# Gate sums of a GRU in six PSUM banks, and its states turned to tokens by DMA

## The edit

The sums of reset, hn and update of a step get a bank each (three banks for even steps, three for odd ones). The products with W_hh are made in three sweeps of 128 columns, each with its semaphore, in place of one of 256 (hn and reset) and one of 128 (update); in "change" and "last" steps the order is reset, update, hn, else reset, hn, update. GpSimd keeps every full state of a pass (`states`), and from t = 2 to 38 makes it only when VectorE has written the next input. The states become tokens by 44 DMAs of SyncE from `states` to `htok`, with no transpose by TensorE and no copy by ScalarE; the factor 1/H goes into the square and into 1/rms, by one more GpSimd operation. The banks of the input products and of the feed-forward part are moved, and the last `shift` no longer waits for the copy of the transposed rounded tokens.

```diff
-        of_gates = psum[:, 0:4 * OW].rearrange("p (b g n) -> p b g n", b=2, g=4)
-        x_bank, rows_bank, cand_bank = bank[4:7], bank[5:7], bank[4]
+        of_gates = psum[:, 0:6 * OW].rearrange("p (b g n) -> p b g n", b=2, g=3)
+        cand_bank = bank[6]
...
+            for t in range(LAST, MAIN):
+                sp.wait_ge(h_full, t + 1)
+                for j, column, row, n in SPANS[place(t)]:
+                    for part in range(KC):
+                        sp.dma_start(*rows_of(place(t), j, column, row, n, part)).then_inc(ffn.rows_in[j], 16)
...
-            def whole_state(t):
+            def whole_state(t, behind):
 
                 pool.wait_ge(new_done, t + 1)
                 pool.wait_ge(old_done, t + 1)
-                pool.tensor_tensor(hcur[:, t % 2, :], share_new[:, t % 2, :], share_old[:, :], ALU.add)\
+                if behind:
+
+                    pool.wait_ge(flat_done, main_count.inputs(t + 1))
+                pool.tensor_tensor(states[:, place(t), :], share_new[:, t % 2, :], share_old[:, :], ALU.add)\
                     .then_inc(h_full, 1)
...
-                whole_state(t)
+                whole_state(t, BLIND <= t + 1 < LAST)
...
-                pe.matmul(all_sums(t)[:, HN:UPDATE, :], by[:, :], gates[:, s, 0:2 * P], start=True, stop=False,
-                          skip_group_check=True)
-                pe.matmul(sums(t, UPDATE), by[:, :], gates[:, s, quarter(UPDATE)], start=True, stop=False,
-                          skip_group_check=True)
+                for gate in (RESET, HN, UPDATE):
+                    pe.matmul(sums(t, gate), by[:, :], gates[:, s, quarter(gate)], start=True, stop=False,
+                              skip_group_check=True)
...
-                    first_products(t, change_hi[:, t % RING, :], whh_hi).then_inc(first_ps, 1)
-                    update_products(t, change_hi[:, t % RING, :], whh_hi).then_inc(update_ps, 1)
+                    products(t, RESET, change_hi[:, t % RING, :], whh_hi).then_inc(reset_ps, 1)
+                    if differs(mode):
+
+                        products(t, UPDATE, change_hi[:, t % RING, :], whh_hi).then_inc(update_ps, 1)
+                        products(t, HN, change_hi[:, t % RING, :], whh_hi).then_inc(hn_ps, 1)
+                    else:
+                        products(t, HN, change_hi[:, t % RING, :], whh_hi).then_inc(hn_ps, 1)
+                        products(t, UPDATE, change_hi[:, t % RING, :], whh_hi).then_inc(update_ps, 1)
...
-                if t > LAST:
-                    turn_rows(t - 1, main_count)
...
             transpose_rounded(ffn, 0)
-
-            pe.wait_ge(ffn.xqT_sb, 1)
             shift(MAIN, carry_h)
...
-                transpose_tokens(S, 1)
...
-                act.activation(htok[j], bank[TOK_BANK[j]][:, :], ACT.Identity, scale=INV_H).then_inc(S.tok_sb, 1)
-                act.wait_ge(S.tok_sb, j + 1)
-                act.activation(scr[:, j, :], htok[j], ACT.Square, accum_out=st[:, j, 0:1]).then_inc(S.ss_done, 1)
+                act.wait_ge(S.rows_in[j], 16 * ROW_LOADS[j])
+                act.activation(scr[:, j, :], htok[j], ACT.Square, scale=INV_H, accum_out=st[:, j, 0:1])\
+                    .then_inc(S.ss_done, 1)
...
                 dve.wait_ge(reset_done, t + 1)
+                if mode != "blind":
+                    dve.wait_ge(hn_ps, c.inputs(t))
```

More of the change, by code:

```diff
@@ L32, in __init__ @@
     def __init__(self, sem, suffix):
-        (self.tok_ps, self.tok_sb, self.xg_a, self.xg_b, self.ss_done, self.rs_chain, self.rs_done,
+        self.rows_in = [sem(f"rows_in{j}" + suffix) for j in range(2)]
+        (self.xg_a, self.xg_b, self.ss_done, self.rs_chain, self.rs_done,
          self.xmax_done, self.q_chain, self.xs_done, self.xy_done, self.xq_done, self.xqT_ps, self.xqT_sb,
@@ L39, in __init__ @@
             sem(n + suffix) for n in (
-             "tok_ps", "tok_sb", "xg_a", "xg_b", "ss_done", "rs_chain", "rs_done", "xmax_done", "q_chain",
+             "xg_a", "xg_b", "ss_done", "rs_chain", "rs_done", "xmax_done", "q_chain",
              "xs_done", "xy_done", "xq_done", "xqT_ps", "xqT_sb", "a_ps", "b_ps", "silu_done", "hh_done",
@@ L142, in gru_ffn_program @@
         share_new = sb("share_new", [P, 2, P], F32)
-        hcur = sb("hcur", [P, 2, P], F32)
+        states = sb("states", [P, STEPS, P], F32)
         starts = sb("starts", [P, 2, P], F32)
@@ L149, in gru_ffn_program @@
         carry_head, keep_head, move_head = (turn_rows_by[:, i, :] for i in range(3))
-        left_at = sb("left_at", [P, P], F32)
-        hist = sb("hist", [P, NBLK, KC, P], F32)
         identf = sb("identf", [P, P], F32)
@@ L206, in all_sums @@
         def all_sums(t):
-            first = t // 2 % 2 * P
-            return of_gates[:, t % 2, 0:3, first:first + P]
+            first = t // 2 % 4 * P
+            return of_gates[:, t % 2, :, first:first + P]
         def sums(t, gate):
@@ L239, in gru_ffn_program @@
                              "wtanh_done", "wq_done"))
-        STEP_NAMES = ("first_ps", "update_ps", "turned_ps", "reset_done", "update_done", "cand_done", "inner_a", "inner_done",
+        STEP_NAMES = ("reset_ps", "hn_ps", "update_ps", "reset_done", "update_done", "cand_done", "inner_a", "inner_done",
                       "keep_done", "new_done", "flat_done", "change_done", "change_a", "low_done", "old_done",
-                      "less_done", "h_full", "base_kept", "gates_kept", "hist_done", "shift_ps", "start_done")
+                      "less_done", "h_full", "base_kept", "gates_kept", "shift_ps", "start_done")
         STEP_SEMS = [sem(n) for n in STEP_NAMES]
-        (first_ps, update_ps, turned_ps, reset_done, update_done, cand_done, inner_a, inner_done, keep_done, new_done, flat_done,
-         change_done, change_a, low_done, old_done, less_done, h_full, base_kept, gates_kept, hist_done, shift_ps,
+        (reset_ps, hn_ps, update_ps, reset_done, update_done, cand_done, inner_a, inner_done, keep_done, new_done, flat_done,
+         change_done, change_a, low_done, old_done, less_done, h_full, base_kept, gates_kept, shift_ps,
          start_done) = STEP_SEMS
@@ L304, in x_home @@
         def x_home(i):
-            return bank[i] if i < AHEAD - 1 else x_bank[0] if i == AHEAD - 1 else x_bank[1 + i % 2]
+            return bank[{AHEAD - 1: 0, AHEAD: AHEAD - 2, AHEAD + 1: 7}.get(i, i)]
         def x_before(i):
-            return i - 1 if i > AHEAD - 1 else (5 if i == AHEAD - 1 else 0)
+            return {AHEAD - 1: 1, AHEAD: AHEAD - 1}.get(i, 0)
         def x_part(t, late_part):
@@ L352, in tanh_pieces @@
             return pieces([t0 + 1 for t0 in MEAN], t)
-        TOK_BANK, XQ_BANK, HIDDEN_BANK, DOWN_BANK = (7, 0), (7, 1), (2, 3), (0, 1)
+        XQ_BANK, HIDDEN_BANK, DOWN_BANK = (0, 3), (6, 7), (0, 3)
+        GATE_BANK, UP_BANK = (1, 4), (2, 5)
         LAST_N = NBLK * NOC - 1
@@ L359, in piece, with rows_of @@
             return slice(m * PIECE, (m + 1) * PIECE)
+        def rows_of(s, j, column, row, n, part):
+            return (htok[j][column:column + n, quarter(part)],
+                    states[part * CHUNKS + row:part * CHUNKS + row + n, s, :])
+        ROW_LOADS = [KC * sum(j == block_of for here in SPANS for block_of, _, _, _ in here) for j in range(NBLK)]
         block = ctx.enter_context(nc.Block())
@@ L487, in inv_rms @@
                     .then_inc(done, 1)
+                if width == 0:
+                    pool.wait_ge(done, 2 * j + 1)
+                    pool.tensor_tensor(st[:, j, dst + 2:dst + 3], st[:, j, dst + 2:dst + 3], INV_H, ALU.mult)\
+                        .then_inc(done, 1)
             def token_gains(S, j):
                 pool.wait_ge(g_in, 48)
-                pool.wait_ge(S.tok_sb, j + 1)
+                pool.wait_ge(S.rows_in[j], 16 * ROW_LOADS[j])
                 pool.tensor_tensor(xg[j][:, 1, :], htok[j], g2r, ALU.mult).then_inc(S.xg_b, 1)
@@ L519, in _ @@
                 else:
-                    share_of_old(t, starts[:, (t + SKIPPED) // STEPS % 2, :] if s == 0 else hcur[:, (t - 1) % 2, :])
+                    share_of_old(t, starts[:, (t + SKIPPED) // STEPS % 2, :] if s == 0 else states[:, s - 1, :])
                 if t + 1 < MAIN and differs(kind(t + 1)):
                     less_base(t, place(t + 1) == 0, place(t + 1), main_count.stored(t + 1 - STEPS))
-                whole_state(t)
+                whole_state(t, BLIND <= t + 1 < LAST)
                 if t == BLIND - 1:
@@ L550, in _ @@
                         for s in range(STEPS):
-                            share_of_old(s, starts[:, 0, :] if s == 0 else hcur[:, (s - 1) % 2, :])
+                            share_of_old(s, starts[:, 0, :] if s == 0 else states[:, s - 1, :])
                             if s + 1 < STEPS:
                                 less_base(s, False, s + 1)
-                            whole_state(s)
+                            whole_state(s, False)
                             if s + 1 < STEPS:
@@ L557, in _ @@
```

(70 more changed lines are left out.)

## The program it belongs to

```python
def cell(h, x):                       # 512 steps in sequence, h has 512 values, 4 rows
    gi = x @ W_ih + b_ih
    gh = h @ W_hh + b_hh
    r = sigmoid(i_r + h_r)
    z = sigmoid(i_z + h_z)
    n = tanh(i_n + r * h_n)
    return (1.0 - z) * n + z * h
hs = scan(cell, cond, x)              # x: [4, 512, 512]
q(v, g) = act_quant(rmsnorm(v, g))    # 8-bit rounding by the largest value of a token
hid = silu(q(hs, g1) @ ternary(w1).T) * (q(hs, g2) @ ternary(w2).T)    # hidden 2048
out = x + q(hid, g3) @ ternary(w3).T
```

## The kernel as it stood

| | |
|---|---|
| time, median of 3 runs | 253.24 us (253.18 to 253.61) |
| profiled execution: its own time, its span | 252.9 us, 251.0 us |
| busy share of the span: TensorE, VectorE, ScalarE, GpSimd | 68%, 67%, 59%, 42% |
| chain that ended last: VectorE, GpSimd, TensorE, "issue", ScalarE | 28%, 20%, 20%, 15%, 9% |
| costliest groups of instructions: L1071, `change_flat` | 27 instructions of 538 ns mean, 14.5 us busy |

### Profiler output for the unedited kernel

One profiled execution on the slowest core, in us unless ns is written; L12 is line 12 of the kernel. 1 busy time (PEld: TensorE's weight loads), 2 busy tenths in 40 slices (PEclk: granted clock), 3 DMA queues, 4 the chain that ended last, 5 costly groups with the idle time before them and its releaser, 6 DMA issues.

```text
span 251.0 us, 7979 instructions; the slowest of 8 cores (245.8 to 251.0 us)
## 1 busy us (share of the span) xinstructions
PE 171.6 (68%) x3232; PEld 115.6 (46%) x3232; DVE 169.1 (67%) x476; ACT 148.1 (59%) x397; POOL 104.9 (42%) x222
## 2 busy tenths in 40 slices
PE   0099987695687887776776677685347617976790
PEld 0034334344466665665655566574336414333250
DVE  0004376788668887887878888658656764889941
ACT  2003655477677777876567787446677744768710
POOL 0001123444244435555555555346883811566200
PEclk9999999999999999999999999799997775999798
DMA  5999999200000255310004547100000000000011
GB/s 121 302 336 328 347 332 232 93 4 0 4 3 3 97 201 206 99 81 3 3 9 166 170 170 206 51 3 3 1 3 1 3 0 0 0 0 5 0 42 50
DMA packets 6586, 23.06 MB, mean 92 GB/s; under 512 B 512, under 2 KB 1416, under 8 KB 5392
## 3 DMA queue, kind: packets, MB, share of 16 engines
q1 hardware_dynamic: 6080, 22.15, 27.3%
q10 hardware_dynamic: 464, 0.35, 0.6%
HBM read 21.98 MB, written 0.52 MB: 90 GB/s over the span
## 4 chain that ended last, share of the span: by engine, by line
DVE 28%; POOL 20%; PE 20%; issue 15%; ACT 9%; DMA 4%; POOLq 0%; DVEq 0%; SPq 0%; ACTq 0%
PE banks L628 5%; PE banks L586 5%; DMA stage<-w_ih 4%; DVE change_flat L1071 4%; POOL room_a L425 4%; POOL share_old L415 4%; PE banks L695 4%; DVE change_hi L1075 3%; POOL hcur L432 3%; DVE share_new L1056 3%; POOL base L442 2%; DVE banks L1048 2%; DVE banks L1043 2%; DVE whh_lo L1118 2%; DVE inner L1048 2%
## 5 line engine op out<-in xcount | busy, mean ns | idle before, releaser
L628 PE MATMUL banks<-whh_hi,change_hi 128*32 128x256 f16 x752 | 30.2, 281 | 46.3 <-DVE change_hi L1075 44.8
L628 PEld LDWEIGHTS banks<-whh_hi,change_hi 128*32 128x32 f16 x752 | 16.1, 97 | 58.9 <-DVE change_hi L1075 56.6
L415 POOL TENSOR_TENSOR share_old<-update,hcur 128x128 f32<-128x128 f32 x45 | 20.8, 462 | 52.0 <-ACT update L850 49.7
L586 PE MATMUL banks<-stage 128*32 128x384 f32 x320 | 30.2, 517 | 12.5 <-DMA stage<-w_ih 12.5
L848 ACT ACTIVATE reset<-banks 128x128 f32<-128x128 f32 x47 | 12.9, 276 | 42.5 <-PE banks L628 42.5
L975 ACT ACTIVATE raw<-raw,at 128x512 f32<-128x512 f32 x48 | 31.7, 710 | 0.0
L432 POOL TENSOR_TENSOR hcur<-share_new,share_old 128x128 f32<-128x128 f32 x50 | 24.3, 486 | 15.8 <-DVE share_new L1056 14.8
L968 ACT ACTIVATE scr<-raw 128x512 f32<-128x512 f32 x38 | 23.3, 618 | 0.0
L586 PEld LDWEIGHTS banks<-stage 128*32 128x32 f32 x320 | 11.0, 115 | 26.1 <-issue 25.0
L611 PE MATMUL banks<-gates,identf 128*128 128x256 f32 x60 | 22.5, 459 | 0.0
L1131 DVE TENSOR_SCALAR stage<-raw 128x512 bf16<-128x512 f32 x48 | 21.2, 442 | 0.0
(11 more groups left out here) (163 smaller groups left out, 370.7 us busy)
## 6 DMA issues: line engine op xcount, KB each, us to landing
raw<-w SPq DMA_DIRECT2D x12, 1024.0 KB, 6.5
stage<-w_ih SPq DMA_DIRECT2D x4, 768.0 KB, 13.9
stage<-w_hh SPq DMA_DIRECT2D x3, 768.0 KB, 18.7
gains<-g SPq DMA_DIRECT2D x1, 1024.0 KB, 27.5
stage<-w_hh SPq DMA_DIRECT2D x2, 384.0 KB, 20.4
stage<-x_t SPq DMA_DIRECT2D x1, 640.0 KB, 7.8
gains<-g SPq DMA_DIRECT2D x2, 256.0 KB, 26.4
stage<-x_res SPq DMA_DIRECT2D x1, 512.0 KB, 9.8
```

The lines of the kernel that those rows point to most:

```text
L415: pool.tensor_tensor(share_old[:, :], update, before, ALU.mult).then_inc(old_done, 1)
L586: return pe.matmul(x_home(i)[tile(j), P:], xT[:, k, tile(place(i))], wih[:, k, j, :], start=(k == 0), stop=(k == KC - 1), skip_group_check ...
L628: last = pe.matmul(all_sums(t)[tile(j), HN:UPDATE, :], state[:, tile(k)], w[:, k, j, 0:2 * P], start=False, stop=False, skip_group_check=True)
```

## Measured

Slower: a run takes 2.4% more time than it did.

The changed kernel takes 259.96 us (median; 257.4 to 261.37) against 253.21 us before; the ratio of the comparison is 1.0245, with an interval of 1.0181 to 1.031. The forecast was 243 us. One of the four executions of the changed kernel, the one of 261.37 us, was in a slower state of the chip; the ratio leaves it out, and the median of the other three is 259.28 us.

A forecast was written before the change was run, and what follows sets the result against it. The prediction took the loop of a step from engine to engine as the bound, with no engine full. Gains of 5.6 + 1 + 1.7 + 2.5 = 10.8 us, some lost as engines fill, gave 243 us, range 238.5 to 247.5.

The forecast's parts named there:

- Three sweeps keep TensorE about as long as two.: On TensorE, three sweeps of 128 columns take about as long as 256 plus 128; the first ends after 0.40 us, not 0.62.
- The forecast's own way to a slower kernel: Sweeps bound by weight loads at 0.4 us each, TensorE filled in 30 steps, DMAs late: 255 us; chance of slower 0.05.
- The full state behind the next input gives 5.6 us in 20 change steps.: In change steps, VectorE's next input takes 0.29 us instead of 0.58, with GpSimd's full state moved into its idle time: 5.6 us.
- 1 us in the last pass.: In the last pass the order of next input and full state stays open, so only 1 us is counted.
- 1.7 us in coarse and base steps by the earlier reset.: In 17 coarse and base steps reset comes 0.22 us earlier; half counted, 0.1 us a step, for 1.7 us.
- 2.5 us behind the last step.: Behind the last step, block 1's gains start at 210, not 213.17; TensorE's products then bind, leaving 2.5 us of 3.

## Afterwards

### Why the prediction was wrong

The forecast was 243 us, the changed kernel takes 259.96 us, 6.75 us more than before.

**The main cause, which the forecast left out, is the supply of TensorE's instructions.** Three sweeps of 16 matmuls a step in place of two, and three matmul calls in place of two for the gates, make 1,308 more matmuls (3,232 to 4,540), each with a weight load. The program comes in 16 KB blocks of 256 instructions by DMA, and in the base and change steps, while the 1 MB loads of w2 and w3 (weights of the feed-forward part) run, TensorE comes to the end of a block before the next is there: it stands still in the middle of a sweep, 5 to 10 times a core, for 13.2 us in all (0.4 us before). With the loads of w2 and w3 cut to 8 KB the changed kernel took 247.67 us; the same cut was worth 1.65 us to the kernel before (1.4 to 3.4 by its interval). With nothing but 1,262 tiny matmuls added, the kernel before took 263.83 us against 253.45. In all runs the pauses stand whole multiples of 128 matmuls apart and end 1.2 to 1.6 us after a 16 KB instruction packet. At one block in step 19, the last base step, that packet started 3.30 us after the block before was begun, against 1.08 us with small loads, while the packet itself took as long (0.99 and 1.09 us). The kernel before has late packets too (4.44 us at one block), but there a block lasts about 6.5 us, in the changed kernel 3.5 to 3.9 us without a pause. The clock adds to it: behind a pause of 2.44 us the granted clock was 0.50 (1.2 GHz) for 7.5 us. What makes the packets start late beside the loads stays open.

The Trainium skill, "Runtime: NRT & Kernel Launch", section "Instruction fetch mechanics", says that the instruction memory is refilled in blocks of 16 KiB, 256 instructions, by the sequencer's own DMA queue. By that, the traces agree: 36 and 26 blocks, and 128 pairs between two pauses. The same section calls the cost of crossing a block mostly hidden; here it cost 13.2 us a core, and the measurement decides.

**"Three sweeps keep TensorE about as long as two."** Right for the engine's work: high and low parts of a step start 0.69 us apart (91.06 to 91.75) with three sweeps, 0.67 us with two (107.34 to 108.01 in the kernel before). The step that failed is the one drawn from it, that 40% more matmuls therefore cost nothing (the forecast added no cost for them): columns were counted, instructions not. The forecast's own way to a slower kernel had its time at 255 us, but by another mechanism, sweeps bound at 0.4 us each and late tokens; the usual change step grew shorter (3.32 us before, 2.95 to 3.03 us after), and the stage behind the last step did not grow (49.9 to 49.0).

**"The full state behind the next input gives 5.6 us in 20 change steps."** The mechanism was right: the next input fell from 0.58 to 0.29 us. The size was not: with this order alone the old kernel took 250.8 us, 2.65 us less. The forecast took the 0.58 us of one row for all change steps, where their mean was 0.53, and counted the whole gain in every one of the 20, while the steps of 3.58 us gained some 0.05 to 0.1 and those of 3.69 us nothing. The change steps gave 3.8 us in the profiled execution, the coarse steps lost 0.6 us (half of it three steps of 3.35 in place of 3.25), which the forecast did not have, and pauses in step 38 on four cores took some of the rest. Of the contention the Trainium skill, "SBUF — State Buffer", section "Who interferes with whom", says that the pair of ports that VectorE and GpSimd share is an exclusive lock; an operation of VectorE with two SBUF inputs meets a GpSimd operation that reads SBUF there. The 0.29 and 0.58 us of such an addition, started 0.04 us ahead of GpSimd's and 0.02 us behind it, agree in that it is held up, but not in a lock to the end: GpSimd's ends at 106.79 and VectorE's at 106.94, which leaves 0.15 us for what takes 0.29 alone (GpSimd's spans are rough). GpSimd's addition of the coarse step, second by 0.04 us, is the slow one there, 0.56 us against 0.45:

```profile
62.36 0.56 POOL L432 TENSOR_TENSOR hcur<-share_new,share_old 128x128 f32<-128x128 f32 x1 [0.41 <-DVE share_new L1056]
```

**"1 us in the last pass."** 0.2 us (34.7 to 34.5). There the order was left open, and an input that starts behind GpSimd's addition is still slow (0.47 us at 202.21 on core 4, GpSimd at 202.07).

**"1.7 us in coarse and base steps by the earlier reset."** About 1.0 us. The base pass gave 0.6 us with small loads (30.3 to 29.7): its steps went from 2.96 to 2.83 and 2.93 us. The coarse pass, on cores where its third step was a short one, took 29.4 us before, 29.7 with the later full state alone and 29.3 in the changed kernel, so the sweeps gave 0.4 us there, nearly all in its last step (3.76 to 3.38), and the later full state took 0.3 of it back. Under the full loads pauses made the base pass 2.7 us longer.

**"2.5 us behind the last step."** 0.9 us (49.9 to 49.0). The forecast allowed an estimated 2.3 us for the DMAs, which no row of the kernel before gives; on core 4 it took 4.1 us from the full state to the tokens, since SyncE needs 0.68 us to issue each of the last rows. The chain of core 4 of the changed kernel (start, duration, what):

```profile
208.71 0.47 POOL states L447
209.19 0.68 SPq L399
209.87 0.04 issue
209.91 0.68 SPq L399
210.59 0.04 issue
210.63 0.68 SPq L399
211.31 0.06 issue
211.37 1.89 DMA room_a<-states
213.25 0.02 issue
213.29 0.09 issue
213.39 1.77 POOL raw L513
```

Summed, what was forecast as 10.8 us is worth 6.7 us in mean span where the loads are small (249.1 to 242.4), part of which the small loads bring to the old kernel too (0.7 us). By the times of the kernels it is 4.1 us (251.8 to 247.67, both with small loads). So even with most of the pauses gone the forecast was 5 to 6 us too good, each term too large.

### What to carry to other kernels

Where an engine runs tens of tiny instructions in a row, count them as well as their columns: a split that leaves its busy time alone can exhaust the instruction blocks. What counts is how long a block of 128 matmuls with their weight loads lasts: 6.5 us hid most of the delay of the next block here, 3.5 to 3.9 us did not. The loss shows as single long steps beside large DMA loads, with idle time that ends in "issue", a multiple of 128 matmuls apart. Look at the longest steps, not the usual one. A DMA that replaces an on-chip transpose is priced by its issues one behind the other plus the landing, and an addition moved behind another engine's is worth it only where that other engine is really held up.

### What the runs showed of the hardware that was not expected

- TensorE stood still for up to 4.4 us (core 7, at 111.88) in the middle of a sweep, for its own program. The kernel before came close to this: it had one pause of 0.5 to 1.3 us on each of four cores, all at the same matmul of TensorE's program (at 157.9 to 159.6).
- TensorE goes on 1.2 to 1.6 us after the packet with its instructions has ended, in all 122 pauses, with large loads or small.
- 1,262 matmuls of 4 columns with their weight loads left the usual steps unchanged (33 of them took 0.38 us at 100.25) and yet cost 10.4 us (7.6 us in mean span), while the blocks they added are 0.16 MB.
- A core-by-core difference comes with it: the sum of the pauses of one execution ran from 9.8 to 16.3 us a core on the same program.
